# First feed-forward of a perceiver layer on one Trainium2 core: experts' weights held in SBUF, tiles taken in pairs, rows turned by plain matmuls

## The chip, the cores and the metric

The kernel runs on one core of a Trainium2 chip. The metric is device time in microseconds of one execution, the median of three runs of the kernel before. Engines: TensorE (PE; its weight loads are shown as PEld), VectorE (DVE), ScalarE (ACT), GpSimd (POOL) and SyncE (SP). SP issues most DMAs, POOL the indirect ones.

## The reference

Everything is float32. `x` is 64 batches of 32 rows of 256 numbers, so 2048 rows. The program is a chain of residual stages on `x`: a small causal cross-attention and a small self-attention (layer 0), the first feed-forward with 32 experts, a large cross-attention to 257 context rows per batch (layer 1), another self-attention and a second feed-forward with 8 experts. The stage that changes is the first feed-forward:

```
n = layernorm(x)                          # 2048 rows of 256
e = argmax(n @ router_w.T + router_b)     # one of 32 experts per row
h = relu(n @ weights1[e] + bias1[e])      # 256 -> 64
x = x + relu(h @ weights2[e] + bias2[e])  # 64 -> 256
```

## The kernel before

`build_program` runs the stages one after the other. `load_phase` fills `x`, `small_attentions` is layer 0's two attentions, `routed_ffn0` (from line 780) the first feed-forward, `cross_attention` the large one, then `small_attentions` again and `routed_ffn1`. Each stage is one or two blocks of five hand-written instruction streams, one per engine, and between blocks all engines meet at a barrier. Order within a block comes from semaphores alone: `wait_ge` on an engine holds everything behind it on that engine.

`routed_ffn0` has two blocks. The **router block** (lines 837 to 1003) works in four passes of 512 rows: layer norm, transposes, logits, argmax, then a count of rows per expert. Every expert's rows get slots in a table `x_slots0` in DRAM, rounded up to whole tiles of 128 slots. The worst case is `TILES0` = (2048 + 32 x 127) // 128 = 47 tiles (line 775), and all 47 are always worked on. SP writes zeros over the whole table (line 844), loads cross-attention's key weights (`nxt.wk`, 1 MB, line 846) and then its other weights and biases (`nxt.loads`, lines 847 and 848: three of 1 MB, four small ones, two of which are written element by element onto partitions). POOL scatters the 16 row tiles, row number beside each row, to their slots (line 1001) and waits for them. `E32` holds each tile's expert.

The **expert block** (lines 1030 to 1138) works tile by tile, with eight buffers for rows (`XS`), weights (`WB`) and results (`Y`):

- SP waits until the tile eight back is through (`s_y`), loads the expert's number into a register (`value_load`, line 1037), loads that expert's weights of 128 x 385 numbers (line 1038) and the 128 rows (line 1042).
- TensorE, in the order `turn(t)`, `hidden(t-1)`, `out(t-2)`: two transposes of 128 x 128 into PSUM (line 1056); the first projection, two products that accumulate 256 -> 64 with 128 columns moving (line 1065); the second, one product with 64 + 1 rows and 256 columns (line 1072), whose extra row of ones adds the bias.
- DVE copies the turned rows out of PSUM (line 1088), and makes the scatter index: the row's number, or a spare row for an empty slot (lines 1093 and 1100).
- ACT applies relu with bias to the hidden values (line 1123) and relu to the results (line 1130).
- POOL scatters 128 result rows to `y_rows0` in DRAM (line 1137).

Ahead of its loop ACT rounds the key weights to a high part (line 1118) and DVE subtracts it to get the low part (line 1104). Behind the loop SP waits for all scatters and loads the results back in four parts (line 1047), and DVE adds them to `x` (line 1113). PSUM tiles `pX`, `pH`, `pY` and the buffers `XT` and `HT` exist twice.

## Time and profile before

| | |
|---|---|
| median of 3 runs | 1904.77 us (1904.46 to 1905.64) |
| profiled execution | 1904.77 us, span of its instructions 1903.0 us |
| mean granted TensorE clock | 0.895 of full speed |
| busy over the span | PE 1610.9 us (85%), DVE 936.4 (49%), ACT 754.1 (40%), POOL 604.8 (32%) |
| router block's first load to the barrier behind the scatters | 241 to 317 us |
| expert block, first turn to last product | 321 to 446 us |
| results added to x | 454 to 460 us |

The profile is one execution. Times in it count from the first instruction; a line number such as L1056 is a line of the kernel; a tile name such as `L0fe_pX` is a buffer of the program (`L0fe` is the expert block, `L0fr` the router block, `L1x` cross-attention, `L1fe` the second feed-forward). Names are followed by the shape: `128*64 128x128` is a weight tile of 128 rows and 64 columns with 128 columns moving. One fp32 product can appear as more than one MATMUL record. "Idle before" is time in which the engine did nothing ahead of such an instruction, with what ended it; "issue" stands where nothing that the profile shows ended it. Ends of matmuls are modelled, so a TensorE that reads busy isn't TensorE at its peak.

### The profile page before, as it was taken

Reading aid. Unit: us, or ns where it says so; the run is one execution under the profiler, and the core shown is the slowest. Engines: PE = TensorE matmul, PEld = TensorE weight load, DVE = VectorE, ACT = ScalarE, POOL = GpSimd, SP = SyncE. Lnnn points to the kernel's source line nnn. Section 1 sums busy time; section 2 is a strip of 40 time slices with the busy share of each in tenths; the row PEclk is TensorE's granted clock in tenths of the full one; section 3 lists DMA queues with packets and bytes.
Section 4 is the critical chain, followed back from the end, with each engine's and each line's share of the span. In section 5 each row is a group of like instructions: output and inputs, shape, how many; then the busy total and the mean of one; then the engine's idle time right before and its main releaser. Section 6 shows DMA issues by size and latency. Waiting matters only on the chain. (4 is left out here: it accounts for less than half of the span.)

```text
span 1903.0 us, 36126 instructions
## 1 busy us (share of the span) xinstructions
PE 1610.9 (85%) x12186; PEld 1167.3 (61%) x12187; DVE 936.4 (49%) x2548; ACT 754.1 (40%) x1679; POOL 604.8 (32%) x605
## 2 busy tenths in 40 slices
PE   6998652995899999999999999695409999999997
PEld 3666441664788787878787877464305555555554
DVE  3678643222767575757575765476402222222222
ACT  4655320222666665657565665452101111111111
POOL 3566413332434242515151522452250111111111
PEclk9999855555999999999999999897559999999999
DMA  4000083653222121313131311101992111111111
GB/s 121 25 3 3 2 224 105 188 179 105 70 56 66 47 75 37 83 28 96 29 91 30 88 36 35 28 2 48 354 346 59 22 22 22 22 22 22 22 23 13
DMA packets 121201, 135.52 MB, mean 71 GB/s; under 512 B 19604, under 2 KB 114452, under 8 KB 119028
## 3 DMA queue, kind: packets, MB, share of 16 engines
q1 hardware_dynamic: 110900, 116.33, 20.9%
q0 software_dynamic: 10176, 17.65, 4.1%
q8 instruction: 63, 1.03, 0.2%
q14 instruction: 62, 0.51, 0.1%
HBM read 102.70 MB, written 31.24 MB: 70 GB/s over the span
## 5 line engine op out<-in xcount | busy, mean ns | idle before, releaser
L1272 PE MATMUL L1x_pS<-L1x_ctx_t_parts,L1x_queries_to_context 128*128 128x258 f32 x1536 | 212.3, 288 | 13.2 <-DVE L1x_probs L1505 12.2
L1272 PEld LDWEIGHTS L1x_pS<-L1x_ctx_t_parts,L1x_queries_to_context 128*128 128x128 f32 x1536 | 197.5, 191 | 19.4 <-DVE L1x_probs L1505 8.5
L1272 PE MATMUL L1x_pM<-L1x_qt_parts,L1x_ctx_parts 128*128 128x512 f32 x768 | 196.5, 404 | 14.1 <-DVE L1x_qt_parts L1494 12.6
L1613 POOL TENSOR_TENSOR L1x_ctx_t_parts<-L1x_ctx_t,L1x_ctx_t_parts 128x514 fp32r<-128x514 f32 x64 | 76.6, 1197 | 395.8 <-ACT L1x_ctx_t_parts L1571 395.8
L2045 POOL DMA_INDIRECT out<-L1fe_y,L1fe_rows x39 | 60.7, 1558 | 421.7 <-DVE L1fe_y L2093 410.9
L2027 ACT ACTIVATE all_x<-L1fe_pG 128x512 f32<-128x512 f32 x78 | 46.6, 597 | 332.7 <-PE L1fe_pG L1975 332.7
L1272 PEld LDWEIGHTS L1x_pM<-L1x_qt_parts,L1x_ctx_parts 128*128 128x128 f32 x768 | 140.2, 188 | 54.4 <-DVE L1x_qt_parts L1494 17.5
L1584 ACT ACTIVATE L1x_pS<-L1x_pS,L1x_neg_max 128x257 f32<-128x257 f32 x256 | 114.8, 448 | 100.9 <-DVE L1x_neg_max L1487 94.6
L1998 PE MATMUL L1fe_pY<-L1f_w_experts,all_x 128*128 x624 | 144.9, 385 | 9.3 <-ACT all_x L2035 9.2
L1975 PE MATMUL L1fe_pG<-L1f_w_experts,all_x 128*128 x312 | 148.6, 599 | 1.2 <-DVE all_x L2055 1.2
L1975 PE MATMUL L1fe_pU<-L1f_w_experts,all_x 128*128 x312 | 146.8, 593 | 0.0
L2086 DVE COPY all_x<-L1fe_pH 128x512 f32<-128x512 f32 x39 | 26.9, 691 | 224.9 <-PE L1fe_pH L1985 224.9
L1998 PEld LDWEIGHTS L1fe_pY<-L1f_w_experts,all_x 128*128 128x128 f32 x624 | 115.3, 190 | 32.5 <-issue 18.4
L1494 DVE TENSOR_TENSOR L1x_qt_parts<-L1x_pA,L1x_qt_parts 128x512 fp32r<-128x512 f32 x128 | 87.1, 685 | 72.4 <-ACT L1x_qt_parts L1543 72.4
L1487 DVE TENSOR_REDUCE L1x_neg_max<-L1x_pS 128x1 f32<-128x257 f32 x256 | 106.0, 418 | 27.0 <-PE L1x_pS L1272 27.0
L1505 DVE TENSOR_SCALAR L1x_probs<-L1x_pS,L1x_recips 128x256 f32<-128x256 f32 x256 | 112.1, 480 | 5.3 <-DVE L1x_recips L1501 0.2
L1975 PEld LDWEIGHTS L1fe_pU<-L1f_w_experts,all_x 128*128 128x128 f32 x312 | 56.5, 190 | 78.3 <-issue 78.2
L1604 POOL TENSOR_TENSOR L1x_ctx_parts<-L1x_ctx,L1x_ctx_parts 128x512 fp32r<-128x512 f32 x64 | 81.8, 1277 | 51.8 <-ACT L1x_ctx_parts L1577 51.8
L1975 PEld LDWEIGHTS L1fe_pG<-L1f_w_experts,all_x 128*128 128x128 f32 x312 | 59.6, 192 | 60.3 <-issue 58.4
L716 POOL TENSOR_TENSOR L_s<-L_s,L_mx 128x512 f32<-128x512 f32 x48 | 53.1, 1123 | 116.8 <-DVE L_mx L578 116.3
L1445 DVE SCALAR_TENSOR_TENSOR L1x_queries_to_context<-L1x_pS,L1x_queries_to_context 128x256 fp32r<-128x256 f32 x160 | 56.9, 414 | 64.5 <-ACT L1x_queries_to_context L1529 63.6
L1620 POOL TENSOR_TENSOR L1x_ctx<-L1x_ctx,L1x_ctx_last_rows 128x512 f32<-128x512 f32 x64 | 82.4, 1287 | 0.0
(249 smaller groups left out, 3009.2 us busy)
## 6 DMA issues: line engine op xcount, KB each, us to landing
L1x_ctx_t<-in_ctxT SPq DMA_DIRECT2D x64, 257.0 KB, 2.7
L1x_ctx<-in_ctx SPq DMA_DIRECT2D x64, 256.0 KB, 2.7
L1f_w_experts<-in_ffn_gu SPq DMA_DIRECT2D x8, 2048.0 KB, 18.3
L0fe_w_expert<-in_ffn_w SPq DMA_DIRECT2D x47, 192.5 KB, 2.5
L1x_ctx_last_rows<-in_ctx_last SPq DMA_DIRECT2D x64, 128.0 KB, 3.1
L1f_w_experts<-in_ffn_d SPq DMA_DIRECT2D x8, 1024.0 KB, 15.5
x_slots<-L0fr_zeros SPq DMA_DIRECT2D x1, 6039.5 KB, 28.2
L0fe_xs<-x_slots SPq DMA_DIRECT2D x47, 128.5 KB, 2.6
```

The lines of the kernel that those rows point to most:

```text
L1272: mm = nc.tensor.matmul(out, lhs(x), rhs(y), start=(first and n == 0), stop=(last and n == len(PARTS) - 1))
L1445: ins = nc.vector.scalar_tensor_tensor(out=Gr[:, 1, m, :, h * L:(h + 1) * L], in0=src, scalar=XD ** -0.5, in1=Gr[:, 0, m, :, h * L:(h + 1) ...
L1487: nc.vector.tensor_reduce(NM[:, i, t:t + 1], pS[t][:, 0:SK], AX.X, ALU.max, negate=True).then_inc(s_nm, 1)
L1494: nc.vector.tensor_tensor(PTr[:, 1, k, :], pA[k][:, :], PTr[:, 0, k, :].bitcast(F32), ALU.subtract).then_inc(s_plo, 1)
L1505: nc.vector.tensor_scalar(PRv[:, i, t, :], pS[t][:, 0:KT * P], RC[:, i, t:t + 1], None, ALU.mult).then_inc(s_p, 1)
L1584: nc.scalar.activation(pS[t][:, 0:SK], pS[t][:, 0:SK], ACT.Exp, bias=NM[:, i, t:t + 1], accum_out=SM[:, i, t:t + 1]).then_inc(s_e, 1)
L1604: nc.gpsimd.tensor_tensor(CXr[:, i, 1], CX[:, i, :, :], CXr[:, i, 0].bitcast(F32), ALU.subtract).then_inc(s_cxl, 1)
L1613: nc.gpsimd.tensor_tensor(CTr[:, i, 1, :, 0:SK], CT[:, :, :], CTr[:, i, 0, :, 0:SK].bitcast(F32), ALU.subtract).then_inc(s_ctl, 1)
L1620: nc.gpsimd.tensor_tensor(CX[:, i, :, :], CX[:, i, :, :], CL[:, i, :].unsqueeze(1).to_broadcast([P, KT, D]), ALU.subtract).then_inc(s_cxd, 1)
L1975: mm = nc.tensor.matmul(bank[n][:, :], XST[:, i, k, :], W[:, bass.ds(e * WE + (k * 2 * F1 + off + n * 512), 512)], start=(k == 0), stop=(k ...
L1998: mm = nc.tensor.matmul(pY[:, :], HT[:, f, :], W[:, bass.ds(e * WE + (GU + f * D), D)], start=(f == 0), stop=(f == FT1 - 1))
L2045: pool.indirect_dma_start(out, bass.IndirectOffsetOnAxis(ap=ID[:, t:t + 1], axis=0), Y[:, t % 2, :], None, bounds_check=P + TOK - 1, oob_i ...
```

## The change

The number of tiles is rounded up to an even 48 and all loops of the expert block run over 24 pairs.

- All 32 experts' weights, 128 x 32 x 385 numbers (6.3 MB), are loaded once into SBUF (`W0`) by four DMAs in the router block, between the zero fill and the key weights. The bias of the first projection now lies right behind its weights. `nxt.loads` leave the router block; SP issues them in the expert block, behind the row loads of the first six pairs.
- SP loads both tiles of a pair with one DMA into one of six buffers. It reads no expert number any more and waits only for `s_id` of six pairs back.
- DVE reads the two expert numbers and copies each tile's first-projection weights and bias (129 numbers wide) from `W0` to `W1`, one pair ahead. TensorE reads the numbers too and takes the second projection's weights from `W0` in place.
- Rows are turned by `matmul` with the identity as moving operand, four per pair, in place of `transpose`.
- PSUM tiles hold a pair; DVE's copy, its two index operations and ACT's relu on the results are done once per pair, ACT's hidden relu once per tile. POOL still scatters tile by tile, with four result buffers of a pair each.
- The split of the key weights stands behind the loop on ACT and DVE instead of ahead of it.
- The results are loaded back into the memory of `XN`.

```diff
-TILES0 = (TOK + NE0 * (P - 1)) // P
+TILES0 = -(-(TOK + NE0 * (P - 1)) // (2 * P)) * 2
...
+        W0 = sb("w_experts", [P, NE0, FW])
...
-        HT = [sb(f"hidden_t{i}", [H0 + 1, P]) for i in range(2)]
+        HT = [sb(f"hidden_t{i}", [H0 + 1, 2, P]) for i in range(2)]
...
+        s_w0 = sem("experts_loaded")
...
                         sp.wait_ge(s_z, 1)
                         sp.dma_start(xs.rearrange("(t p) d -> p t d", p=P),
                                      ZR[:, :].unsqueeze(1).to_broadcast([P, TILES0, XE])).then_inc(s_zf, 16)
+                        for q in range(0, NE0, NE0 // 4):
+                            sp.dma_start(W0[:, q:q + NE0 // 4, :], dram["ffn0_w"][q:q + NE0 // 4].rearrange("e p n -> p e n")
+                                         ).then_inc(s_w0, 16)
                         sp.dma_start(nxt.wk, nxt.wk_src).then_inc(nxt.wk_loaded, 16)
-                        for dst, src in nxt.loads:
-                            sp.dma_start(dst, src).then_inc(nxt.loaded, 16)
...
-            NB = 8
-            XS = [a3.sb(f"xs{i}", [P, XE]) for i in range(NB)]
-            WB = [a3.sb(f"w_expert{i}", [P, FW]) for i in range(NB)]
-            XT = [a3.sb(f"xt{i}", [P, KT, P]) for i in range(2)]
-            Y = [a3.sb(f"y{i}", [P, D]) for i in range(NB)]
...
+            PB, YB = 6, 4
+            XS = [a3.sb(f"xs{i}", [P, 2, XE]) for i in range(PB)]
+            W1 = [a3.sb(f"w1_{i}", [P, 2, KT * H0 + 1]) for i in range(YB)]
+            XT = [a3.sb(f"xt{i}", [P, 2, KT, P]) for i in range(2)]
+            Y = [a3.sb(f"y{i}", [P, 2, D]) for i in range(YB)]
+            ID = a3.sb("rows", [P, TILES0], U32)
+            PR = a3.sb("pad_row", [P, TILES0])
+            YR = XN[:, :, 0:D]
...
-            N = TILES0
...
+            N = TILES0 // 2
...
+                    for u in range(N):
+                        if u == PB:
+                            with nc.allow_non_contiguous_dma(reason="biases onto partitions"):
+                                for dst, src in nxt.loads:
+                                    sp.dma_start(dst, src).then_inc(nxt.loaded, 16)
+                        if u >= PB:
+                            sp.wait_ge(s_id, u - PB + 1)
+                        sp.dma_start(XS[u % PB][:, :, :], xs[2 * u * P:(2 * u + 2) * P, :].rearrange("(j p) d -> p j d", p=P)
+                                     ).then_inc(s_xs[u % PB], 16)
+                    for i in range(YB):
+                        sp.wait_ge(s_ys[i], 32 * len(range(i, N, YB)))
                     y = ys[1:1 + TOK, :].rearrange("(t p) d -> p t d", p=P)
                     for c in range(PASSES):
                         sp.dma_start(YR[:, c * TPC:(c + 1) * TPC, :], y[:, c * TPC:(c + 1) * TPC, :]
...
-                            mm = nc.tensor.transpose(pX[t % 2][:, k, :], XS[t % NB][:, k * P:(k + 1) * P],
-                                                     g["ident"][:, :])
+                    def turn(u):
+                        pe.wait_ge(s_xs[u % PB], 16 * uses(u, PB))
+                        wait(pe, s_te, u - 1)
+                        for j in range(2):
+                            for k in range(KT):
+                                mm = nc.tensor.matmul(pX[u % 2][:, j, k, :], XS[u % PB][:, j, k * P:(k + 1) * P],
+                                                      g["ident"][:, :], start=True, stop=True)
                         mm.then_inc(s_t, 1)
...
-                        pe.wait_ge(s_wb[t % NB], uses(t))
...
+                    def second_weights(t):
+                        e = pe.value_load(E32[0:1, t:t + 1], min_val=0, max_val=NE0 - 1)
+                        return W0[0:H0 + 1, :, :].rearrange("p e n -> p (e n)")[:, bass.ds(e * FW + (KT * H0 + 1), D)]
+                    def hidden(u):
+                        pe.wait_ge(s_wc, u + 1)
+                        pe.wait_ge(s_te, u + 1)
+                        wait(pe, s_hr, u - 1)
+                        for j in range(2):
+                            for k in range(KT):
+                                mm = nc.tensor.matmul(pH[u % 2][:, j, :], W1[u % YB][:, j, k * H0:(k + 1) * H0],
+                                                      XT[u % 2][:, j, k, :], start=(k == 0), stop=(k == KT - 1))
                         mm.then_inc(s_h, 1)
...
+                    def out(u):
+                        w2 = [second_weights(2 * u + j) for j in range(2)]
+                        pe.wait_ge(s_hr, u + 1)
+                        wait(pe, s_ye, u - 1)
+                        for j in range(2):
+                            mm = nc.tensor.matmul(pY[u % 2][:, j, :], HT[u % 2][:, j, :],
+                                                  w2[j],
+                                                  start=True, stop=True)
+                        mm.then_inc(s_y, 1)
+                    pe.wait_ge(s_w0, 64)
+                    for u in range(N + 2):
+                        if u < N:
+                            turn(u)
+                        if 0 <= u - 1 < N:
+                            hidden(u - 1)
+                        if u >= 2:
+                            out(u - 2)
...
+                    def first_weights(u):
+                        if u >= YB:
+                            dve.wait_ge(s_hr, u - YB + 1)
+                        for j in range(2):
+                            e = dve.value_load(E32[0:1, 2 * u + j:2 * u + j + 1], min_val=0, max_val=NE0 - 1)
+                            ins = nc.vector.tensor_copy(W1[u % YB][:, j, :], W0[:, :, :].rearrange("p e n -> p (e n)")[
+                                :, bass.ds(e * FW, KT * H0 + 1)])
+                        ins.then_inc(s_wc, 1)
+                    def rows_across(u):
+                        dve.wait_ge(s_t, u + 1)
+                        wait(dve, s_h, u - 1)
+                        nc.vector.tensor_copy(XT[u % 2][:, :, :, :], pX[u % 2][:, :, :, :]).then_inc(s_te, 1)
+                    def pad_rows(u):
+                        nc.vector.scalar_tensor_tensor(out=PR[:, 2 * u:2 * u + 2], in0=XS[u % PB][:, :, D], scalar=0.0,
+                                                       in1=PAD[:, 2 * u:2 * u + 2], op0=ALU.is_equal, op1=ALU.mult
+                                                       ).then_inc(s_pr, 1)
+                    def rows_known(u):
+                        dve.wait_ge(s_pr, u + 1)
+                        nc.vector.tensor_tensor(ID[:, 2 * u:2 * u + 2], PR[:, 2 * u:2 * u + 2], XS[u % PB][:, :, D], ALU.add
                                                 ).then_inc(s_id, 1)
+                    dve.wait_ge(s_w0, 64)
+                    first_weights(0)
+                    for u in range(N):
+                        rows_across(u)
+                        if u + 1 < N:
+                            first_weights(u + 1)
+                        pad_rows(u)
+                        rows_known(u)
                     dve.wait_ge(nxt.wk_split, 1)
                     nc.vector.tensor_tensor(nxt.wk_parts[:, 1, :, :], nxt.wk, nxt.wk_parts[:, 0, :, :].bitcast(F32),
                                             ALU.subtract).then_inc(nxt.wk_split, 1)
...
                     for c in range(PASSES):
                         dve.wait_ge(s_yr[c], 16)
                         rows = slice(c * TPC, (c + 1) * TPC)
...
+                    for u in range(N + 1):
+                        if u < N:
+                            act.wait_ge(s_h, u + 1)
+                            wait(act, s_y, u - 1)
+                            for j in range(2):
+                                ins = nc.scalar.activation(HT[u % 2][0:H0, j, :], pH[u % 2][:, j, :], ACT.Relu,
+                                                           bias=W1[u % YB][0:H0, j, KT * H0:KT * H0 + 1])
+                            ins.then_inc(s_hr, 1)
+                        if u > 0:
+                            v = u - 1
+                            act.wait_ge(s_y, v + 1)
+                            if v >= YB:
+                                act.wait_ge(s_ys[v % YB], 32 * uses(v - YB, YB))
+                            nc.scalar.activation(Y[v % YB][:, :, :], pY[v % 2][:, :, :], ACT.Relu).then_inc(s_ye, 1)
                     act.wait_ge(nxt.wk_loaded, 16)
                     nc.scalar.copy(nxt.wk_parts[:, 0, :, :], nxt.wk).then_inc(nxt.wk_split, 1)
...
+                    for t in range(TILES0):
+                        u, j = t // 2, t % 2
+                        if j == 0:
+                            pool.wait_ge(s_ye, u + 1)
+                            pool.wait_ge(s_id, u + 1)
+                        pool.indirect_dma_start(ys, bass.IndirectOffsetOnAxis(ap=ID[:, t:t + 1], axis=0),
+                                                Y[u % YB][:, j, :], None).then_inc(s_ys[u % YB], 16)
...
     w0[:, :, 0:KT * H0] = f["L0_ffn_weights1"].reshape(NE0, KT, P, H0).transpose(0, 2, 1, 3).reshape(NE0, P, KT * H0)
-    w0[:, 0:H0, KT * H0:KT * H0 + D] = f["L0_ffn_weights2"]
-    w0[:, H0, KT * H0:KT * H0 + D] = f["L0_ffn_bias2"]
-    w0[:, 0:H0, FW - 1] = f["L0_ffn_bias1"]
+    w0[:, 0:H0, KT * H0 + 1:FW] = f["L0_ffn_weights2"]
+    w0[:, H0, KT * H0 + 1:FW] = f["L0_ffn_bias2"]
+    w0[:, 0:H0, KT * H0] = f["L0_ffn_bias1"]
```

## Rows read from the trace of the kernel before

**Rows 1.** The page: TensorE clock granted, in tenths, over 40 slices.
```profile
PEclk9999855555999999999999999897559999999999
```

**Rows 2.** Window: us; busy PE, PEld, DVE, ACT, POOL; clock; DMA share; GB/s.
```profile
330.00:440.00 110.00, 110.00 (x337) 70.19 (x336) 29.56 (x126) 31.30 (x84) 40.29 (x42) 0.50 0.58 173
```

**Rows 3.** Timeline, TensorE, one tile: start, length, line, tile, shape, records.
```profile
382.73 0.63 PE L1056 MATMUL L0fe_pX<-all_ident,L0fe_xs 128*128 128x128 f32 x2
383.29 1.12 PE L1065 MATMUL L0fe_pH<-L0fe_xt,L0fe_w_expert 128*64 128x128 f32 x4
384.34 1.22 PE L1072 MATMUL L0fe_pY<-L0fe_w_expert,L0f_hidden_t 65*128 65x256 f32 x2
385.35 0.63 PE L1056 MATMUL L0fe_pX<-all_ident,L0fe_xs 128*128 128x128 f32 x2
385.91 0.48 PE L1065 MATMUL L0fe_pH<-L0fe_xt,L0fe_w_expert 128*64 128x128 f32 x1
```

**Rows 4.** Windows, router stage and start of cross-attention, columns as above.
```profile
275.00:280.00 5.00, 5.00 (x25) 5.00 (x25) 2.63 (x20) 0.00 (x0) 0.00 (x0) 0.50 1.03 398
...
468.00:472.00 4.00, 4.00 (x11) 3.10 (x10) 0.97 (x2) 1.47 (x3) 0.38 (x1) 0.50 0.60 168
472.00:476.00 4.00, 4.00 (x18) 3.45 (x17) 1.78 (x4) 1.89 (x4) 0.00 (x0) 0.89 0.00 0
...
484.00:488.00 4.00, 2.64 (x30) 2.29 (x31) 4.00 (x13) 3.38 (x7) 0.06 (x1) 1.00 0.00 0
...
492.00:496.00 4.00, 1.97 (x9) 2.00 (x10) 1.34 (x4) 2.59 (x10) 1.33 (x2) 0.67 0.25 86
```

**Rows 5.** Timeline of TensorE in the last stage, at full clock.
```profile
1453.44 1.04 PE L1985 MATMUL L1fe_pH<-all_ident,all_x 128*128 128x128 f32 x8
1454.31 0.38 PE L1965 MATMUL L1fe_pX<-all_ident,all_x 128*128 128x128 f32 x2
1454.92 3.72 PE L1998 MATMUL L1fe_pY<-L1f_w_experts,all_x 128*128 x16 [0.23 <-ACT all_x L2035]
```

**Rows 6.** Timeline, one scatter of the router stage on POOL.
```profile
312.45 0.96 POOL L1001 DMA_INDIRECT x_slots<-L0f_xn,L0f_slots  x1 [0.30 <-issue]
```

**Rows 7.** Timeline, start of the expert stage; SPq is SP's DMA issue.
```profile
317.35 1.90 ACT L1118 CAST L1w_wk_parts<-L1w_mixed_context 128x2048 fp32r<-128x2048 f32 x1 [42.94 <-PEq L63]
318.31 0.36 SPq L1038 DMA_DIRECT2D L0fe_w_expert<-in_ffn_w  x1
318.72 0.43 SPq L1042 DMA_DIRECT2D L0fe_xs<-x_slots  x1
...
319.96 0.35 SPq L1038 DMA_DIRECT2D L0fe_w_expert<-in_ffn_w  x1
...
321.25 0.69 PE L1056 MATMUL L0fe_pX<-all_ident,L0fe_xs 128*128 128x128 f32 x2 [36.04 <-DMA L0fe_xs<-x_slots]
```

**Rows 8.** Groups by line: busy us, mean ns | idle before, releaser.
```profile
L2086 DVE COPY all_x<-L1fe_pH 128x512 f32<-128x512 f32 x39 | 26.9, 691 | 224.9 <-PE L1fe_pH L1985 224.9
...
L1123 ACT ACTIVATE L0f_hidden_t<-L0fe_pH,L0fe_w_expert 64x128 f32<-64x128 f32 x47 | 17.0, 362 | 55.8 <-PE L0fe_pH L1065 55.8
L1093 DVE TENSOR_SCALAR L0fe_pad_row<-L0fe_xs,L0f_pad_rows 128x1 f32<-128x1 f32 x47 | 9.6, 204 | 0.0
L1100 DVE TENSOR_TENSOR L0fe_row<-L0fe_pad_row,L0fe_xs 128x1 uint32<-128x1 f32 x47 | 7.5, 159 | 1.6
```

**Rows 9.** Timeline of SP's DMA issues in the router stage.
```profile
271.56 6.05 SPq L848 DMA_DIRECT2D L1w_bq<-in_L1x_bq  x1
...
282.77 1.79 SPq L848 DMA_DIRECT2D L1w_bo<-in_L1x_bo  x1
```

**Rows 10.** DMA issues, router stage: count, KB, us to landing.
```profile
x_slots<-L0fr_zeros SPq DMA_DIRECT2D x1, 6039.5 KB, 28.2
```

**Rows 11.** Timeline, end of the expert stage.
```profile
444.24 2.08 PE L1072 MATMUL L0fe_pY<-L0fe_w_expert,L0f_hidden_t 65*128 65x256 f32 x4
...
454.00 1.22 DVE L1113 TENSOR_TENSOR all_x<-all_x,L0fe_y_rows 128x1024 f32<-128x1024 f32 x1 [12.15 <-DMA L0fe_y_rows<-y_rows]
```

More of the change, by code:

```diff
@@ L925, in _ @@
                     for i in range(2):
[L926 removed]
+                        nc.vector.memset(HT[i][H0:H0 + 1, :, :], 1.0)
                     step(nc.vector.memset(TB[:, 0, 0:1], 0.0))
@@ L1020, in routed_ffn0, with uses @@
             s_yr, s_x = [a3.sem(f"y_loaded{c}") for c in range(PASSES)], a3.sem("x_updated")
[L1021 to L1028 removed]
+            pX = [a3.ps(f"pX{i}", [P, 2, KT, P]) for i in range(2)]
+            pH = [a3.ps(f"pH{i}", [H0, 2, P]) for i in range(2)]
+            pY = [a3.ps(f"pY{i}", [P, 2, D]) for i in range(2)]
+            N = TILES0 // 2
+            def uses(u, n):
+                return u // n + 1
             with nc.Block() as block:
@@ L1051, in _ @@
                 def _(pe):
-                    def turn(t):
-                        pe.wait_ge(s_xs[t % NB], uses(t))
-                        wait(pe, s_te, t - 1)
-                        for k in range(KT):
-                            mm = nc.tensor.transpose(pX[t % 2][:, k, :], XS[t % NB][:, k * P:(k + 1) * P],
-                                                     g["ident"][:, :])
-                        mm.then_inc(s_t, 1)
-                    def hidden(t):
-                        pe.wait_ge(s_wb[t % NB], uses(t))
-                        pe.wait_ge(s_te, t + 1)
-                        wait(pe, s_hr, t - 1)
-                        for k in range(KT):
-                            mm = nc.tensor.matmul(pH[t % 2][:, :], WB[t % NB][:, k * H0:(k + 1) * H0],
-                                                  XT[t % 2][:, k, :], start=(k == 0), stop=(k == KT - 1))
-                        mm.then_inc(s_h, 1)
@@ L1069, in out @@
-                    def out(t):
-                        pe.wait_ge(s_hr, t + 1)
-                        wait(pe, s_ye, t - 1)
-                        nc.tensor.matmul(pY[t % 2][:, :], HT[t % 2][:, :], WB[t % NB][0:H0 + 1, KT * H0:KT * H0 + D],
-                                         start=True, stop=True).then_inc(s_y, 1)
-                    for t in range(N + 2):
-                        if t < N:
-                            turn(t)
-                        if 0 <= t - 1 < N:
-                            hidden(t - 1)
-                        if t >= 2:
-                            out(t - 2)
+                    def turn(u):
[5 more added lines that the diff above has]
+                                                      g["ident"][:, :], start=True, stop=True)
+                        mm.then_inc(s_t, 1)
@@ L1105, in _ @@
                                             ALU.subtract).then_inc(nxt.wk_split, 1)
-                    for t in range(N):
-                        rows_across(t)
-                        pad_row(t)
-                        row_known(t)
                     for c in range(PASSES):
@@ L1117, in _ @@
                     act.wait_ge(nxt.wk_loaded, 16)
                     nc.scalar.copy(nxt.wk_parts[:, 0, :, :], nxt.wk).then_inc(nxt.wk_split, 1)
-                    for t in range(N + 1):
-                        if t < N:
-                            act.wait_ge(s_h, t + 1)
-                            wait(act, s_y, t - 1)
-                            nc.scalar.activation(HT[t % 2][0:H0, :], pH[t % 2][:, :], ACT.Relu,
-                                                 bias=WB[t % NB][0:H0, FW - 1:FW]).then_inc(s_hr, 1)
-                        if t > 0:
-                            u = t - 1
-                            act.wait_ge(s_y, u + 1)
-                            if u >= NB:
-                                act.wait_ge(s_ys[u % NB], uses(u - NB))
-                            nc.scalar.activation(Y[u % NB][:, :], pY[u % 2][:, :], ACT.Relu).then_inc(s_ye, 1)
```

46 lines of the change are left out of this document (3 added, 43 removed).

## Prediction

> **What bounds the kernel now.** The page comes first, with the granted TensorE clock in its slices [rows 1]. The digits 5 in slices 5 to 8 are the first feed-forward; there the clock is at its lower level, 1.2 GHz, while before and behind it stands at 2.4 GHz. The chain on the page covers only the last stage, so for this stage I cut windows. In the 110 us from 330 to 440 TensorE reads busy throughout, at granted clock 0.50; DVE is busy 29.56 us, ACT 31.30, POOL 40.29, and the DMA engines 0.58 of the time [rows 2]. So the expert loop is bound by TensorE at half clock, and no other resource is over six tenths. The stage stands between two barriers with nothing of another stage beside it: what it loses in length the kernel loses.
>
> One tile of the loop, in time order [rows 3]: two transposes start at 382.73, the first projection's 4 records at 383.29, the second's 2 at 384.34, the next transposes at 385.35: a period of 2.62 us. A group's length is its spacings plus one record's own length. For the 4 records of the first projection (1.12 us, one alone 0.48) a spacing is (1.12 - 0.48)/3 = 0.213 us; a transpose is one record of that spacing, a plain fp32 product of 128 columns two, the second projection's 256 columns two of 0.427. That makes 2 x 0.213 + 4 x 0.213 + 2 x 0.427 = 2.13 us, and 0.49 us is left as three gaps between the groups.
>
> **Why the clock is low, and what it needs.** The clock stayed at 0.50 through 110 us of a TensorE that reads full [rows 2], and through 5.00 of 5 us of router products that move only 32 columns (the first of [rows 4]). It rose when cross-attention's projections, plain fp32 products of 256 columns, ran through a 4 us window without a gap (0.50, then 0.89), and once up it held with TensorE busy 2.64 of 4 us; it fell at 1.97 of 4 [rows 4]. So reading busy isn't enough; what sets the expert loop apart is that (0.43 + 0.49)/2.62 = 35% of each tile goes into transposes and gaps. After the change the same arithmetic at half clock gives per pair 8 x 0.213 (turning, now 4 products of two records) + 8 x 0.213 + 4 x 0.427 = 5.12 us of plain products and one set of gaps, 0.49: 91% plain. I take it that this raises the clock as 468 to 476 did.
>
> The Trainium skill, "TensorE: Matmul & The Clock Gate", Part 4, says that transpose mode does not count as busy for the clock. By that rule the forecast below holds; if it were false here, the rival of the low clock would. The trace agrees as far as it goes: full by its records, at the low level.
>
> **Part by part, TensorE at full clock.** Prices from the last stage, where the clock is up [rows 5]. Eight transposes take 1.04 us and two 0.38: (1.04 - 0.38)/6 = 0.110 apart. Sixteen records of 256 columns take 3.72 us, 0.2325 each with the last one's own length in it. From 1453.44 to 1454.92, ten transposes at 0.110 leave 0.38 us of gaps with two changes of operation. A plain record of 128 columns at full clock is not shown; it is between half of today's 0.213 (0.107) and the 0.190 to 0.2325 of a full record beside its weight load; I take 0.12, near the transposes, which load as many weights and move as many columns. A pair is then:
> - turning, 4 products: 8 x 0.12 = 0.96 (bounds 0.86 to 1.5);
> - first projection: 8 x 0.12 = 0.96;
> - second projection: 4 x 0.2325 = 0.93;
> - three gaps: 0.40 (0.3 to 0.49).
> Sum 3.25 us, bounds 2.9 and 4.4 if all went to the top, which nothing suggests together; I use 2.75 to 3.9. The tiles go from 47 to 48, so 24 pairs: 78.0 us. The first 5 us or so run at half clock, which costs 2.5.
>
> **What must keep up beside it.** POOL: 48 scatters, each 0.96 + 0.30 = 1.26 [rows 6]: 2.52 per pair, a floor of 60.5 us, under TensorE's. DVE: a PSUM copy of 512 columns 0.69, index operations 0.20 + 0.16 [rows 8], two new weight copies of 129 columns, not shown; between 0.16 and the 0.69 of a copy four times as wide, I take 0.2. The two register loads of the expert number are the unknown: SP has one today between its row load's end (318.72 + 0.43 = 319.15) and the next weight load (319.96), 0.81 us with the address arithmetic [rows 7]. Zero if the sequencer runs ahead, two times 0.81 if not: DVE needs 0.69 + 0.4 + 0.36 = 1.45 plus 0 to 1.62, that is 1.5 to 3.1 per pair; hidden even at the top. ACT: two of 0.36 [rows 8] and one copy of 512 columns, taken as DVE's 0.69: 1.41, hidden. TensorE's own two register loads stand behind the first projection's instructions; the waits around them are on work a pair old, so its sequencer should run ahead of the array and hide 1.62 us under 3.25.
>
> **Start.** ACT starts at 317.35 behind the barrier, SP's first load at 318.31, the first rows at 318.72, the first transpose at 321.25 [rows 7]. The rows now go first, without a register load and a weight load ahead of them: 0.9 us sooner; twice the bytes give back some 0.3. First turn at 320.6. The first copy of weights stands ahead of DVE's first row copy and fits into the 3 us of the row load. The split of the key weights (1.90 on ACT, then some 2 on DVE) moves behind the loop, where DVE sits idle for 12.15 us until the results are loaded [rows 11]: nothing either way. The cover would be gone only if those loads landed within 4 us of the last activation.
>
> **Resident weights.** They are 6.3 MB ahead of the key weights in the router stage, in place of 3.2 MB of cross-attention weights. SP issues the last of those at 282.77 + 1.79 today [rows 9]. The extra 3.1 MB take 8 us at the 398 GB/s of [rows 4], 15 at the rate of the zero fill (6039.5 KB in 28.2 us [rows 10]): done by 302 at most, needed at 318. Nothing. In the loop 47 x 192.5 KB go away.
>
> **The moved loads.** 3.2 MB are now put in SP's queue after six row loads. The queue moves 173/0.58 = 298 GB/s at full share [rows 2]: the six take 5.3 us from 317.7. The three large ones take 7.7 us at 398 GB/s; the small ones had SP issuing from 271.56 to 284.56 [rows 9], partly held up by what was ahead: 0 to 13, I take 4. Scatters of the first pairs add some 3 us and the seventh row load 2. It lands at 317.7 + 5.3 + 7.7 + 4 + 3 + 2 = 339.7; TensorE wants it at 320.6 + 2.5 + 6 x 3.25 = 342.6. Bounds -3 to +8 us late. I enter 1 us. The other five buffers are refilled right behind it.
>
> **Sum.** TensorE's end: 320.6 + 2.5 + 78.0 + 1.0 = 402.1; today 444.24 + 2.08 = 446.3 [rows 11]. Minus 44.2. Behind it two scatters instead of one (+1.26) and a wider last activation (+0.3): minus 42.6. The profiled execution took 1904.77 us with a span of 1903.0, and 1904.77 is also the median: 1904.8 - 42.6 = 1862.
>
> **Rivals.**
> - Low clock (10%), the one that ends slower. Turning is twice as many records, and if the clock stays at 0.50 a pair is 5.12 + 0.49 = 5.61 us: 134.6 us, end 320.6 + 134.6 = 455.2, +8.9 and +1.6 behind: 1915. It decides at one point: whether the clock rises in the first ten microseconds of the loop. For it: [rows 2] and the first of [rows 4], where full records didn't raise it. Against: the 35% above, and the rise at 468.
> - Register loads in the open (13%): if TensorE's sequencer doesn't run ahead, up to 2 x 0.81 per pair, 39 us in all: 1901 at the full price, 1881 at half. Against: the last stage's down projection has such a register load in front of it and still starts behind ten transposes with 0.38 us of gaps in all [rows 5].
> - Rows late (12%): the seventh pair's rows 8 us late, with a fall of the clock behind so long an idle stretch and 2.5 us to raise it again: +10 on the forecast, 1872.
> - Turning dearer (3%). If plain turning took four records' worth of a transpose instead of two, 16 x 0.110 - 0.96 = +0.8 per pair, +19 us: 1881. The same page of the Trainium skill, under Terms, lists transpose mode as 4x faster for fp32, which would be this case and speaks against the change. The rows speak for two: 4 records for two products [rows 3].
> - As forecast: 62%.
>
> **The numbers.** A measurement of this kernel tells some 0.2% (4 us) from no change. The range takes in pairs of 2.75 (12 us less: 1850), late rows, dearer turning and half-exposed register loads, and leaves out the low clock and the fully exposed loads: 1848 to 1890. Faster: all but the low clock and the edge of the exposed loads, 0.88; same 0.02; slower 0.10.
>
> **What would show it.** Right: the clock 1.00 from about 325 to 400; first turn near 320.6; DVE's first-row copies 3.0 to 3.5 us apart; POOL nearly full (2.5 of each 3.25); 8 records of turning per pair; the seventh turn waiting at most a few us for its rows; key weights' split after the loop beside the scatter and its load. Wrong: clock 0.50 across the loop; a gap ahead of each second projection released by "issue"; DVE without idle time; a DMA named as releaser more than once in the loop.

## The result, and the profile after

The changed kernel takes **1852.67 us** (median of 4 runs, 1851.67 to 1854.26) against 1904.62 before on the same chip: ratio 0.9732, 95% interval 0.9715 to 0.9749, so 52 us less. The forecast was 1862. The profiled execution after has a span of 1850.9 us, 52.1 under the 1903.0 of before.

The page after: span, busy time of the engines, granted clock over 40 slices.

```profile
span 1850.9 us, 36178 instructions
PE 1556.8 (84%) x12290; PEld 1149.8 (62%) x12291; DVE 937.3 (51%) x2527; ACT 748.4 (40%) x1657; POOL 606.8 (33%) x606
PEclk9999855988999999999999998995569999999999
```

Against [rows 1] (a slice is some 47 us; the fives before are slices 6 to 10, not 5 to 8 as the prediction read them): the sixth and seventh, 5 in both, are the router stage and the loop's first microseconds; the eighth to tenth, 5 before, now read 9, 8 and 8, with the pause between the stages and cross-attention's opening in the last two. TensorE has 104 records more and 54 us less of busy time.

Windows of the changed kernel (columns as in [rows 2]):

```profile
320.00:325.00 5.00, 5.00 (x33) 4.59 (x33) 2.24 (x8) 0.61 (x2) 0.00 (x0) 0.77 1.01 331
325.00:330.00 5.00, 4.98 (x34) 4.24 (x34) 2.99 (x13) 1.83 (x5) 1.61 (x2) 1.00 1.03 394
...
335.00:340.00 5.00, 1.90 (x9) 1.45 (x9) 0.56 (x4) 1.21 (x3) 2.88 (x3) 0.94 0.99 297
340.00:345.00 5.00, 5.00 (x27) 4.23 (x26) 1.42 (x6) 1.21 (x3) 0.07 (x1) 0.72 0.56 186
...
346.00:396.00 50.00, 50.00 (x334) 43.05 (x335) 22.03 (x81) 20.98 (x53) 32.21 (x34) 1.00 0.48 148
```

The clock rises in the first 5 us of the loop, dips once around 340, and is 1.00 to the end: [rows 2] showed 0.50 through 110 us. TensorE is still full, now at 2.4 GHz; POOL is next at 32.21 of 50.

Timeline of TensorE, the wait at 339 and one steady pair (columns as in [rows 3]; bracket: idle before, releaser):

```profile
339.18 1.89 PE L1059 MATMUL L0fe_pX<-all_ident,L0fe_xs 128*128 128x128 f32 x8 [3.10 <-DMA L0fe_xs<-x_slots]
341.01 1.96 PE L1074 MATMUL L0fe_pH<-L0fe_xt,L0fe_w 128*64 128x128 f32 x8
342.90 1.13 PE L1083 MATMUL L0fe_pY<-L0f_w_experts,L0f_hidden_t 65*128 x4
343.87 1.05 PE L1059 MATMUL L0fe_pX<-all_ident,L0fe_xs 128*128 128x128 f32 x8
...
346.83 1.05 PE L1059 MATMUL L0fe_pX<-all_ident,L0fe_xs 128*128 128x128 f32 x8
347.82 1.09 PE L1074 MATMUL L0fe_pH<-L0fe_xt,L0fe_w 128*64 128x128 f32 x8
348.84 1.13 PE L1083 MATMUL L0fe_pY<-L0f_w_experts,L0f_hidden_t 65*128 x4
349.81 0.61 PE L1059 MATMUL L0fe_pX<-all_ident,L0fe_xs 128*128 128x128 f32 x4
```

A pair takes 349.81 - 346.83 = 2.98 us (2.97 where several are averaged) against 2 x 2.62 = 5.24 before. The seventh turn waits 3.10 us for its rows, and the pair behind it runs partly at the low clock: 343.87 - 339.18 = 4.69 in place of 2.97. So late rows cost 3.1 + 1.7 = 4.8 us.

The waits of the loop's stretch (316 to 400: total, times, longest), and two groups by line:

```profile
PE L0fe_pX L1059 <- DMA L0fe_xs<-x_slots: 38.2, 2, 35.1
POOL y_rows L1166 <- ACT L0fe_y L1155: 36.0, 22, 15.4
DVE L0fe_w L1105 <- issue: 35.6, 25, 23.1
DVE L0fe_xt L1112 <- PE L0fe_pX L1059: 28.3, 22, 5.0
PEld L0fe_pY L1083 <- issue: 4.9, 24, 0.7
```
```profile
L1112 DVE COPY L0fe_xt<-L0fe_pX 128x512 f32<-128x512 f32 x24 | 16.6, 691 | 28.3 <-PE L0fe_pX L1059 28.3
L1105 DVE COPY L0fe_w<-L0f_w_experts 128x129 f32 x48 | 11.0, 229 | 36.8 <-issue 35.6
```

TensorE waits for a DMA twice: once for the first rows (35.1 is the idle time since the router stage) and once for the seventh pair's. Its own register loads can at most be the 4.9 us on the weight loads' side, which run ahead of the products. DVE's show as "issue", (35.6 - 23.1) / 24 = 0.52 us once a pair, and DVE has them to spare.

Timeline of the stage's end, to be held against [rows 11]:

```profile
396.93 1.13 PE L1083 MATMUL L0fe_pY<-L0f_w_experts,L0f_hidden_t 65*128 x4 [0.32 <-issue]
...
398.59 1.89 ACT L1157 CAST L1w_wk_parts<-L1w_mixed_context 128x2048 fp32r<-128x2048 f32 x1
...
400.51 2.30 DVE L1133 TENSOR_TENSOR L1w_wk_parts<-L1w_mixed_context,L1w_wk_parts 128x2048 fp32r<-128x2048 f32 x1 [7.06 <-ACT L1w_wk_parts L1157]
401.75 1.89 POOL L1166 DMA_INDIRECT y_rows<-L0fe_y,L0fe_rows  x1 [0.30 <-issue]
405.16 2.01 SPq L1049 DMA_DIRECT2D L0f_xn<-y_rows  x4
409.10 1.22 DVE L1138 TENSOR_TENSOR all_x<-all_x,L0f_xn 128x1024 f32<-128x1024 f32 x1 [6.29 <-DMA L0f_xn<-y_rows]
```

**Where the time went**, as marks of the two traces, before and after:

| mark | before | after | difference |
|---|---|---|---|
| first turn of the expert loop | 321.25 | 319.55 | -1.7 |
| its last product ends | 446.3 | 398.06 | -48.2 |
| first addition of the results | 454.00 | 409.10 | -44.9 |
| cross-attention starts | 461.5 | 416.05 | -45.5 |
| its first mix of the context | 503.7 | 455.8 | -47.9 |
| its last mix | 1177.0 | 1122.7 | -54.3 |
| last stage's last turn | 1871.2 | 1818.9 | -52.3 |

The stage gives 45.5 us. Another 6.4 come from inside cross-attention's loop, none of whose work the diff changes. That part was not in the forecast, and has an experiment of its own below.

### The profile page after: what moved, and what is told of

It is laid out like the page before. It is cut to its first block and busy times, and to the rows that moved or that the text cites. A ratio compares the mean times of both kernels' runs of the same rounds, so it can differ in the third digit from the quotient of the medians.

```text
span 1850.9 us, 36178 instructions
## 1 busy us (share of the span) xinstructions
PE 1556.8 (84%) x12290; PEld 1149.8 (62%) x12291; DVE 937.3 (51%) x2527; ACT 748.4 (40%) x1657; POOL 606.8 (33%) x606
## 3 DMA queue, kind: packets, MB, share of 16 engines
q8 instruction: 64, 1.05, 0.2%
## 5 line engine op out<-in xcount | busy, mean ns | idle before, releaser
L1301 PE MATMUL L1x_pS<-L1x_ctx_t_parts,L1x_queries_to_context 128*128 128x258 f32 x1536 | 210.9, 287 | 13.2 <-DVE L1x_probs L1534 12.2
```

The costliest lines, as they stand in the source:

```text
L1301: mm = nc.tensor.matmul(out, lhs(x), rhs(y), start=(first and n == 0), stop=(last and n == len(PARTS) - 1))
```

## The experiments

Theory A, formed when the trace after was seen: it is the changes from one operation to the next (each costs a short gap; six per two tiles before, three per pair after) that held the clock down, not transposing as such. Theory B, the prediction's: transposes don't count for the clock, plain products do. C: the resident weights, which take transfers and waits out of the loop.

### Transposes back, and half of them back

The first kernel turns by transposes again, the second only the pair's second tile.

```diff
-    mm = nc.tensor.matmul(pX[u % 2][:, j, k, :], XS[...], g["ident"][:, :], start=True, stop=True)
+    mm = nc.tensor.transpose(pX[u % 2][:, j, k, :], XS[...], g["ident"][:, :])
```

> The changed kernel with the four turning products of a pair put back to transposes, all else kept. Theory (the plain products release the clock, and that is the gain): the clock stays at 0.50 in the expert loop, a pair is 4 x 0.213 + 8 x 0.213 + 4 x 0.427 + 0.49 = 4.75 us, 24 pairs 114 us in place of 78.5, the rows never run late: 1885 us or so. Rival (the gain comes from pairs, fewer gaps and resident weights, the clock rises anyway): a pair is 2.97 - 0.44 = 2.53, at POOL's floor of 2.52, and the kernel takes 1842 us, faster than the changed one.

> The changed kernel with the first tile of each pair turned by plain products and the second by transposes. Theory (enough plain work keeps the clock up): a pair is 12 + 4 + 4 records, 2.97 - 0.44 = 2.53 us, near POOL's 2.52: up to 10 us less than the changed kernel, 1843, less whatever a late seventh pair costs more. Rival (any transposes hold the clock down): 0.50, a pair of 5.2 us, 1895 or more.

Measured: 1848.14 us (1841.00 to 1851.06), ratio 0.9701 (0.9677 to 0.9725); half: 1846.64 (1841.61 to 1851.36), ratio 0.9702 (0.9682 to 0.9722). B's forecast of 1885 us fails: with transposes alone the kernel is no slower. A window and a stretch of TensorE's timeline, all transposes:

```profile
340.00:345.00 5.00, 5.00 (x20) 3.88 (x19) 1.62 (x6) 1.21 (x3) 0.59 (x1) 0.50 0.58 189
345.00:350.00 5.00, 5.00 (x19) 3.88 (x19) 1.59 (x7) 1.21 (x3) 2.16 (x3) 0.50 0.36 105
350.00:370.00 20.00, 20.00 (x125) 15.94 (x123) 10.34 (x39) 9.37 (x24) 14.14 (x16) 0.98 0.66 182
```
```profile
338.49 1.11 PE L1059 MATMUL L0fe_pX<-all_ident,L0fe_xs 128*128 128x128 f32 x4 [3.83 <-DMA L0fe_xs<-x_slots]
...
343.30 1.06 PE L1059 MATMUL L0fe_pX<-all_ident,L0fe_xs 128*128 128x128 f32 x4
...
351.91 0.60 PE L1059 MATMUL L0fe_pX<-all_ident,L0fe_xs 128*128 128x128 f32 x4
...
369.53 0.60 PE L1059 MATMUL L0fe_pX<-all_ident,L0fe_xs 128*128 128x128 f32 x4
370.06 1.09 PE L1074 MATMUL L0fe_pH<-L0fe_xt,L0fe_w 128*64 128x128 f32 x8
371.08 1.13 PE L1083 MATMUL L0fe_pY<-L0f_w_experts,L0f_hidden_t 65*128 x4
372.05 0.60 PE L1059 MATMUL L0fe_pX<-all_ident,L0fe_xs 128*128 128x128 f32 x4
```

A pair at full clock takes 372.05 - 369.53 = 2.52 us: 0.45 less than with plain turning. But behind the wait for the rows the clock stays low for some 12 us, and three pairs take 351.91 - 338.49 = 13.4 us in place of 3 x 2.52; with plain turning it was back within one pair, at a loss of 1.7. So plain turning is worth 5.9 - 1.7 = 4.2 us here, and costs 24 x 0.45 = 10.8. The medians, 4.5 us apart, lie within each other's spread. With half of the turns plain the wait was 1.37 us, and the clock didn't fall behind it.

### Every transpose issued twice

```diff
+    for _ in range(2):
         mm = nc.tensor.transpose(pX[u % 2][:, j, k, :], XS[...], g["ident"][:, :])
```

> The changed kernel with transposes in place of plain turning, and each transpose issued twice into the same place: eight transpose records per pair, as many as plain turning has. At half clock a pair is 8 x 0.213 + 3.41 + 0.49 = 5.6 us, of which 3.41 (61%) is plain work, less than the 65% of a tile of the kernel before, and 5.12 (91%) is work of any kind, as in the changed kernel. Theory A (transposes count like any matmul, and what held the clock down before were the gaps between groups): the clock rises within 10 us, a pair is 2.97, the kernel takes about 1853 us, like the changed one. Theory B (only plain work counts): 0.50 through the loop, 24 pairs of 5.6, about 1900 us. Theory B is what the Trainium skill says, TensorE: Matmul & The Clock Gate, Part 4.

Measured: 1852.17 us (1851.62 to 1858.77), ratio 0.9732 (0.9710 to 0.9755), the changed kernel's own time. The clock too:

```profile
PEclk9999855988999999999999998995569999999999
```
```profile
340.00:345.00 5.00, 5.00 (x34) 4.11 (x33) 2.60 (x9) 1.83 (x5) 1.54 (x3) 1.00 0.65 213
```

Eight transposes in the place of four plain products (8 records either way) leave the same row of clock digits, and a pair of 2.95 us. In this kernel a record of a transpose did as much for the clock as one of a product: by the working of the expectation only 61% of a pair at half clock is plain work here, less than the 65% of a tile before, and yet the clock rose. This settles B, which the run with four transposes (3.41 of 4.76 us plain, 72%) could not. The Trainium skill, "TensorE: Matmul & The Clock Gate", Part 4, has it that transpose mode does not count as busy; this run says otherwise, and the measurement decides.

### TensorE's groups split again

The kernel with transposes, pairs, resident weights and prefetch kept; only TensorE's order is per tile again, with six changes of operation in a pair.

```diff
     for u in range(N + 2):
-        if u < N:
-            turn(u)
-        if 0 <= u - 1 < N:
-            hidden(u - 1)
-        if u >= 2:
-            out(u - 2)
+        for j in range(2):
+            if u < N:
+                turn(u, j)
+            if 0 <= u - 1 < N:
+                hidden(u - 1, j)
+            if u >= 2:
+                out(u - 2, j)
```

> The pair kernel with transposes, TensorE's groups split by tile: turn, first projection, second projection of one tile, then of the other; same instructions, waits and signals per pair, six changes of operation in place of three. Theory A (gaps between groups hold the clock down): a pair has 6 gaps of 0.16 again, 4.26 + 0.98 = 5.24 us at half clock, the clock stays at 0.50 as before the change, 24 pairs are 126 us, about 1895 us. Rival C (it was something else of the change: rows ready in advance, resident weights, fewer DMAs): the clock rises, a pair is 2.8 to 2.9, about 1850 us.

Measured: 1898.0 us (1891.92 to 1901.71), ratio 0.9965 (0.9950 to 0.9981): nearly all of the gain is gone. Windows and timeline:

```profile
325.00:330.00 5.00, 5.00 (x26) 3.45 (x26) 1.83 (x8) 1.81 (x5) 0.54 (x1) 0.88 1.02 395
330.00:340.00 10.00, 8.36 (x47) 5.51 (x46) 4.13 (x15) 3.64 (x9) 6.86 (x8) 0.99 0.91 251
340.00:345.00 5.00, 5.00 (x17) 3.11 (x16) 1.38 (x5) 1.21 (x3) 0.83 (x2) 0.50 0.65 220
...
350.00:370.00 20.00, 20.00 (x62) 12.71 (x60) 5.51 (x20) 4.44 (x12) 7.38 (x8) 0.50 0.34 104
```
```profile
369.57 0.63 PE L1059 MATMUL L0fe_pX<-all_ident,L0fe_xs 128*128 128x128 f32 x2
370.14 1.12 PE L1075 MATMUL L0fe_pH<-L0fe_xt,L0fe_w 128*64 128x128 f32 x4
371.18 1.22 PE L1085 MATMUL L0fe_pY<-L0f_w_experts,L0f_hidden_t 65*128 x2
372.20 0.63 PE L1059 MATMUL L0fe_pX<-all_ident,L0fe_xs 128*128 128x128 f32 x2
```

The same durations and the same 2.63 us as in [rows 3], although no weight transfer is left in the loop. Behind the wait for the rows (1.64 us here) the clock fell, and with six gaps per pair it didn't rise again in the 99 us that the loop had left; with three, behind a wait of 3.83 us, it did. That is Theory A, and C as the whole cause falls: what is left of the gain, 1904.15 - 1898.0 = 6.2 us, is the size of the saving inside cross-attention, which this kernel's trace shows too (667.2 us from first to last mix).

Six gaps alone don't keep the clock down, though. In this execution it rose at about 326, with the groups per tile, and stood at 1.00 to about 340, at 2.87 us a pair, through the wait and one tile more. Why it rose there and not before isn't shown (before, the first turns also waited 0.98 and 0.30 us for rows). Split groups with the loads moved early, so without the wait, were not run: if the clock held there, longer groups would be worth only 2.87 - 2.52 = 0.35 us a pair. Nor was grouping alone, without the resident weights. The profiled execution, span 1890.1, is the shortest of the seven, and starts cross-attention 4.5 us sooner than before, by the loop's first stretch.

### Plain turning alone, in the kernel before

```diff
-    mm = nc.tensor.transpose(pX[t % 2][:, k, :], XS[t % NB][:, k * P:(k + 1) * P], g["ident"][:, :])
+    mm = nc.tensor.matmul(pX[t % 2][:, k, :], XS[t % NB][:, k * P:(k + 1) * P], g["ident"][:, :], start=True, stop=True)
```

> The kernel before with its two transposes per tile made plain products, nothing else changed. Theory: the clock rises within some 10 us of the loop, a tile is 8 records at 0.111, 2 at 0.222 and three gaps of 0.1, 1.63 us, 47 tiles 77 us in place of 125: about 1860 us, most of the gain from one line. Rival (pairs and resident weights are needed): the clock stays at 0.50, or SP's two loads and a register load per tile (1.55 us apart in the prologue) starve TensorE and the clock falls again: a tile of 3.05 us, 1925 us.

Measured: four runs, 1863.56, 1864.35, 1922.05 and 1924.03 us, with a mean clock over the span of 0.926, 0.924, 0.892 and 0.890; no median stands for them. The profiled execution is one of the first two (span 1862.6): clock 1.00 from 330 on, a tile 1.66 us. Of the other two there is no trace; that their loop ran at the low clock is an estimate: 47 x (3.05 - 1.66) = 65 us, less some low stretch that the first two have too, fits the 59 between them, and their lower mean clock fits as well. So one line alone can bring some 40 us in one run and cost 19 in the next. It has more work between the same six gaps: 0.98 us of them per two tiles in 5.24 + 4 x 0.213 = 6.1 at half clock, where before they lay in 5.24. By this estimate the clock sometimes rises and sometimes not. The 1923 us are the nearest thing on record to the prediction's rival of the low clock (1915).

### The moved loads put back

The three large and four small loads of cross-attention issued in the router stage again, behind the key weights.

```diff
     sp.dma_start(nxt.wk, nxt.wk_src).then_inc(nxt.wk_loaded, 16)
+    for dst, src in nxt.loads:
+        sp.dma_start(dst, src).then_inc(nxt.loaded, 16)
...
     for u in range(N):
-        if u == PB:
-            with nc.allow_non_contiguous_dma(reason="biases onto partitions"):
-                for dst, src in nxt.loads:
-                    sp.dma_start(dst, src).then_inc(nxt.loaded, 16)
```

> The changed kernel with cross-attention's loads back in the router block, behind the experts' and the key weights. Theory: the wait of 3.10 us for the seventh pair's rows and the slow clock behind it go, the seventh turn starts 2.97 us behind the sixth and every turn behind it 5 us sooner; the loads end near 303 us, before the router block does: 5 us less than the changed kernel, 1847.5. Rival (the loads only move the wait: the router block or its scatters end later by what they take, up to 8 us): no gain or a loss.

Measured: 1852.14 us (1849.92 to 1853.74), ratio 0.9732 (0.9719 to 0.9746), not distinguishable from the change as it is. TensorE's timeline has no wait left:

```profile
335.74 1.06 PE L1057 MATMUL L0fe_pX<-all_ident,L0fe_xs 128*128 128x128 f32 x8
...
338.72 1.05 PE L1057 MATMUL L0fe_pX<-all_ident,L0fe_xs 128*128 128x128 f32 x8
```

Cross-attention starts at 411.0 in place of 416.05. Of these 5 us 2 are given back before its first mix (452.8 for 455.8), where the opening has a stretch of 6.8 us at the low clock in place of one of 3.4; the medians don't show the rest, which is inside the spread of the runs. The router stage carries the loads without being late: its last scatter is at 311.3 against 311.8.

### Both together

Transposes, and the loads in the router stage.

> Transposes for turning, and cross-attention's loads back in the router block. If the wait for the seventh pair's rows made the clock fall in the run with transposes (3.83 us of waiting, then two to three pairs of 4.76 us in place of 2.52), both go: 9 us less than that run, 1839. Rival: the loop is as much shorter, but the first pass of cross-attention meets a second stretch of low clock, as in the run with early loads alone, and gives 2 to 5 us back: 1843.

Measured: **1839.93 us** (1835.38 to 1843.18), ratio 0.9656 (0.9637 to 0.9675), 13 us better than the change. From 325 on the clock is 1.00; a pair takes 2.52 us. There TensorE reads 10.00 of 10, and POOL issues a scatter every 0.96 + 0.30 = 1.26 us: both engines are at 2.52 per pair, so taking more off TensorE would bring nothing. Against the kernel with the loads early, 24 x 0.45 = 10.8 us of the 12.2 between the medians is plain turning's price. With no wait for rows, transposes have no low stretch to pay for.

### ScalarE's program shifted

Cross-attention's loop runs six passes. Before, ScalarE stands still for 1.7 to 1.9 us at each jump back (first fence, before; second, after):

```profile
642.59 0.61 ACT L1577 CAST L1x_ctx_parts<-L1x_ctx 128x512 fp32r<-128x512 f32 x1
...
645.00 1.57 ACT L1523 ACTIVATE L1x_qt_parts<-L1x_pS,L1w_bq 128x256 fp32r<-128x256 f32 x4 [1.80 <-PE L1x_pA L1296]
...
646.04 1.13 PE L1296 MATMUL L1x_pS<-L1x_xt,L1w_wq 128*128 128x256 f32 x4 [0.71 <-DVE L1x_qt_parts L1438]
```
```profile
594.47 0.61 ACT L1606 CAST L1x_ctx_parts<-L1x_ctx 128x512 fp32r<-128x512 f32 x1
594.97 1.57 ACT L1552 ACTIVATE L1x_qt_parts<-L1x_pS,L1w_bq 128x256 fp32r<-128x256 f32 x4
```

Before, the activation starts 3.29 us behind the first record of the product that it reads (`L1x_pS`, from 641.71), after only 1.38 us (594.97 against 593.59); the product that the view names, `L1x_pA`, is another one. TensorE then waits for ScalarE's result by way of DVE. This is worth 1.25 us at each of five jumps back, 6.25 of the 6.4. One more thing differs, a queue of instruction fetches (packets, MB, share; first before, then after):

```profile
q14 instruction: 62, 0.51, 0.1%
```
```profile
q14 instruction: 34, 0.28, 0.1%
```
Between the first and the last mix alone it is 36 packets against 11, so five more at each jump. In the 1.80 us themselves (643.2 to 645.0) the trace shows none, so how a fetch would hold ScalarE up isn't shown.

The change shortens ScalarE's program ahead of this loop, so the suspicion is where the loop's instructions lie. Four kernels move them, by N one-element copies on ScalarE at the end of the router stage, where it idles (and one memset of their tile on DVE):

```diff
+    for i in range(N):
+        nc.scalar.copy(CL0[:, i:i + 1], CL0[:, 128:129])
```

> The changed kernel with 46 copies of one element added to ACT's stream at the end of the router block, where ACT has nothing to do for 60 us. Theory (cross-attention lost 1.25 us per pass in the kernel before because ACT waited 1.8 us at the jump back of its loop, with fetches on its instruction queue; the shorter stream of the change moved the loop to where none are needed): the shift brings back some of it, the ACT queue's packets rise from 34 toward 62 and the passes get up to 1.25 us longer, up to 7 us in all; or this shift is not one that matters and nothing changes. Rival (the 1.25 us come from the chip of that execution or from the data's place): cross-attention stays as it is at any shift.

> The kernel before with 64 one-element copies put into ScalarE's program at the end of the router stage, where it idles, and nothing else. If the 1.80 us that ScalarE waits at each jump back of cross-attention's loop comes from where its instructions lie, some such shift removes it: 34 instead of 62 packets in the queue that fetches ScalarE's instructions, and 667 instead of 673 us from the first to the last mix of cross-attention, total about 1898. If it comes from the timing with which the expert stage hands over, or from what else the change touched, the shift does nothing: 62 packets, 673 us, total 1904.

> The same with 128 copies. If placement decides, at least one of the two shifts (64 or 128) should fall on the other side; if both read 62 packets and 673 us, placement at this point isn't it, or the shift is a multiple of what matters. Total 1898 or 1904.

> The changed kernel with 128 such copies. If placement decides, this may bring the wait back: 62 packets, 673 us across cross-attention, total 1858. If it is not placement: 34 packets, 667 us, 1852.

| kernel | N | fetch packets | first to last mix, us | time of one run |
|---|---|---|---|---|
| before | 0 | 62 | 673.3 | 1904.6 (median) |
| before | 64 | 37 | 667.0 | 1898.4 |
| before | 128 | 63 | 673.3 | 1902.7 |
| after | 0 | 34 | 666.9 | 1852.7 (median) |
| after | 46 | 34 | 667.2 | 1852.0 |
| after | 128 | 36 | 667.1 | 1850.7 |

The three kernels with 64 and 128 copies ran on another chip, where the kernel before took 1906.4 us in its one run. Single times can't carry a difference of 6 us; the stretch between the mixes, read from each trace, does.

The same place in the kernel before with 64 copies:

```profile
642.67 0.61 ACT L1581 CAST L1x_ctx_parts<-L1x_ctx 128x512 fp32r<-128x512 f32 x1
643.18 1.57 ACT L1527 ACTIVATE L1x_qt_parts<-L1x_pS,L1w_bq 128x256 fp32r<-128x256 f32 x4
```

64 instructions that compute nothing take the wait out of the kernel before, and with 128 it is back; the fetch packets go with it each time. So 6.3 us of the 52 belong to the placement of ScalarE's instructions, not to anything that the change means to do. The changed kernel didn't lose them with 46 or 128 copies. What about the placement decides (an alignment, how far the jump reaches) wasn't tried.

## Why the prediction was right, and where it was not

Time and sign were right, and the time was within the range, but 9 us too long. Inside the stage part of that is luck: misses of -7.8 us (start and pairs) and +5.0 (rows and tail) offset one another. The 6.5 us outside the stage were in no term, and add to what is left.

**The low clock bounds the stage: right.** The clock's rise carries the gain: a pair takes 2.97 us where two tiles took 5.24, and where the clock stays low for most of the loop (groups split) the change gives 0.35%.

**Why it rises: half wrong.** The step that failed is "35% of each tile goes into transposes and gaps": the transposes didn't belong there. Per two tiles at half clock, the gaps were 0.98 us in 5.24 before (never up), and with split groups too (down for good once fallen, but up in the loop's first stretch); 0.98 in 6.1, as worked out above, with plain turning alone (up in the traced run, by the times not in two others); 0.49 in the 4.76 of 343.30 to 348.06 with pairs and transposes (up again some 12 us behind the wait); 0.49 in 5.6, the prediction's 5.12 + 0.49, as changed (up at once). In this order what follows a fall goes by gaps, and none of it by the kind of record. The first stretch of the kernel with split groups doesn't fit the order, so gaps aren't the whole of it, and the rest stays open. Longer groups brought the gain (1848 us against 1898, by TensorE's order alone); plain turning made the rise quicker and costs 0.45 us a pair once it is there. Had the change been pairs and transposes, the same reasoning would have given the low clock, as the expectation for that run did, wrongly.

**The pair, 3.25 us forecast, 2.97 measured: -6.7 us over 24.** The 128-column record is 0.111 apart (0.12 taken), four of the second projection 0.89 (0.93), and the gaps 0.31 (0.40 taken, from the 0.38 of [rows 5], of which 0.23 is a wait for ACT and not a gap between operations).

**Start.** First turn 319.55 (320.6 forecast); some 0.7 of that difference is an earlier router stage. The stretch at low clock cost 1.7 (336.08 - 319.55 = 16.5 us up to the seventh turn, where the same work at full clock is 6 x 2.97 - 2.94 = 14.9; the 2.94 are explained below), 2.5 forecast. The loop's end gives that back: it takes 0.7 more than whole pairs.

**Seventh pair's rows: 1 us entered, 4.8 measured**, within the bounds of -3 to +8. The landing was forecast at 339.7 and the turn began at 339.18, though by another split: the small loads had SP issuing for 11 us (322.00 to 333.06; 4 taken of 0 to 13), and behind them the row load needed some 6 from its issue at 333.10. What failed is "TensorE wants it at 320.6 + 2.5 + 6 x 3.25 = 342.6": it came to it at 339.18 - 3.10 = 336.08. Of those 6.5 us the start gives 1.05, the shorter low stretch 0.8 and the shorter pairs 6 x 0.28 = 1.7; 2.94 are a first projection and two second ones (1.02 + 2 x 0.96) that don't lie ahead of the seventh turn yet, since turning runs one pair ahead of the first projection and two ahead of the second. The whole loop gets that back at its end, the seventh turn doesn't, and I counted whole pairs. So the rival of late rows came in at about half its price (4.8 of 8 + 2.5), its fall of the clock included.

**Behind the loop.** Forecast +1.6, measured 446.3 to 461.5 before against 398.06 to 416.05 after: +2.8. At the end TensorE's last products come without turns between them, faster than POOL's 1.26 us a scatter: the last six scatters start 1.26 apart, the last one at 401.75, 3.05 us after the activation that it needs had ended (398.10 + 0.60). I had counted one scatter more. The key weights' split lies beside it at no cost, as said.

**Register loads, resident weights, router stage: as said.** TensorE's are hidden, DVE has room for its 0.52 a pair; router scatters end at 311.8 against 312.5.

**Sum.** Start -1.05, pairs -6.7, rows +3.8, tail +1.2, against the forecast: 2.9 less (45.5 for 42.6). The step from 45.5 to 52 was in no term: 6.3 from ScalarE's placement, 2.4 from cross-attention's opening, and some 2 given back behind it (the last mix is 54.3 ahead, the end 52.3); the causes of the last two stay open.

## What to carry to other kernels

Where TensorE reads full but its clock reads 0.50, count the changes of operation, and try like work in longer groups before making any of it dearer (here that alone was 1848 us against 1898). When the clock is up, take the cheaper form back and time it; it may no longer be needed. A wait of 3 us costs more than 3 us where it lets the clock fall (4.8 here), so keep a run of small DMAs out of the queue that feeds TensorE. And compare also the stages that a change doesn't touch: with a loop, a shift of the code alone can be worth more than the effect that is looked for.

## What the runs showed that was not expected

- A transpose record does as much for the clock as a product's (1852.17 against 1852.67 us). In fp32 four transposes are 4 records and four products 8, each some 0.11 us: plain turning costs twice, not the 4x that the Trainium skill, "TensorE: Matmul & The Clock Gate", gives under Terms.
- TensorE at 100% busy in the profile can stay at 0.50 for 100 us; the gaps of 0.16 us at each change of operation are hidden in the records' modelled lengths.
- With plain turning alone, the same program took 1863.6 or 1924.0 us on one chip, by the estimate above by whether the clock rose in the loop.
- With split groups the clock stood at 1.00 from 326 to 340 and then, behind a wait of 1.64 us, at 0.50 for the 99 us that were left, under the same work.
- ScalarE stood still for 1.7 to 1.9 us at each jump back of a loop with 62 or 63 packets in the instruction queue, and not at all with 34 to 37.
